# Eight weight loads for the last stage are issued after the last block's ranks instead of after the last attention tile

### Which function is being tuned?

```python
def _route(xf, router_w, correction_bias):
    logits = xf @ router_w.T
    scores = jax.nn.sigmoid(logits)
    sfc = scores + correction_bias[None, :]
    grp = sfc.reshape(T, G, E // G)
    top2, _ = jax.lax.top_k(grp, 2)
    group_scores = top2.sum(-1)
    _, gidx = jax.lax.top_k(group_scores, TOPK_GROUP)
    ...
    _, tidx = jax.lax.top_k(masked, K)
    tw = jnp.take_along_axis(scores, tidx, axis=1)
    tw = tw / (tw.sum(-1, keepdims=True) + 1e-20)
    return (tidx, tw * SCALE)
...
def body(acc, ew):
    wu, wd, c = ew
    return (acc + c[:, None] * (relu2(xf @ wu) @ wd), None)
routed, _ = jax.lax.scan(body, jnp.zeros_like(xf), (up_w, down_w, combine.T))
shared = relu2(xf @ shared_up_w) @ shared_down_w
...
x = x + _L0_ffn_ref(_L0_cond2_ref(x, ...), ...)
```

### What was edited?

SyncE waits for one semaphore more ahead of the eight up-weight loads: that of the PSUM bank from which VectorE copies the last block's ranks (L2103).

```diff
@@ -1469,6 +1469,8 @@
                 sp.dma_start(w_su, up2s).then_inc(route_in, 16)
                 sp.dma_start(w_sd, down2s).then_inc(route_in, 16)
                 sp.wait_ge(tile_done, NT)
+                bank, count = place["R", NB - 1]
+                sp.wait_ge(freed[bank], count)
                 for e in range(0, E2, WCOLS):
                     sp.dma_start(w_up[:, e:e + WCOLS], up2[:, e:e + WCOLS]).then_inc(w_res, 16)
```

### What did one profiled run look like?

The page is one execution under the profiler, slowest core; times in us unless marked ns, Lnnn a source line. Parts: engine busy times, 40 slices in busy tenths (PEclk is TensorE's granted clock), DMA queues, the critical chain, the costliest instruction groups (busy, mean ns, idle before and its releaser), DMA issues. The chain is left out here.

```text
span 1938.6 us, 35191 instructions
## 1 busy us (share of the span) xinstructions
PE 1484.3 (77%) x11884; PEld 1174.9 (61%) x11885; DVE 1090.7 (56%) x2619; ACT 776.8 (40%) x1394; POOL 1004.0 (52%) x938
## 2 busy tenths in 40 slices
PE   6868885899879998898898985137777877777773
PEld 4557783566556776676666753126666767666662
DVE  6545553677755586777767875413232455455445
ACT  3323332556544564555645543113333333333331
POOL 4664545888631125455554566434454555555553
PEclk9989987999998999999999988658888888899886
DMA  9955343699630001111111117463444676676645
GB/s 300 280 189 157 118 145 115 190 289 302 201 109 1 2 9 67 48 56 56 50 61 47 54 64 266 144 193 118 124 133 136 200 222 218 209 218 206 187 144 177
DMA packets 193523, 281.23 MB, mean 145 GB/s; under 512 B 28515, under 2 KB 160240, under 8 KB 190582
## 3 DMA queue, kind: packets, MB, share of 16 engines
q1 hardware_dynamic: 145446, 155.12, 28.1%
q0 software_dynamic: 34560, 84.30, 12.3%
q10 hardware_dynamic: 13392, 40.11, 6.3%
HBM read 137.66 MB, written 152.25 MB: 150 GB/s over the span
## 5 line engine op out<-in xcount | busy, mean ns | idle before, releaser
L2365 POOL DMA_INDIRECT y_rows<-se_ys,se_yidx x320 | 324.9, 1015 | 315.3 <-issue 281.4
L1532 POOL DMA_INDIRECT x_slots<-wide,a_sidx x256 | 257.6, 1006 | 95.1 <-issue 70.7
L2394 PE MATMUL ps<-wide,se_hT 128*128 x640 | 188.4, 447 | 107.4 <-ACT se_hT L2445 90.8
L1519 POOL TENSOR_TENSOR flat<-flat,a_rs 128x512 f32<-128x512 f32 x64 | 70.1, 1096 | 286.2 <-DVE a_rs L2009 284.3
L2394 PEld LDWEIGHTS ps<-wide,se_hT 128*128 128x128 f32 x640 | 137.1, 225 | 132.3 <-issue 112.0
L2425 PE MATMUL ps<-w_up,se_xsT 128*128 x1280 | 171.5, 291 | 5.0 <-issue 4.3
L2425 PEld LDWEIGHTS ps<-w_up,se_xsT 128*128 128x128 f32 x1280 | 161.6, 205 | 12.3 <-issue 11.8
L2511 DVE SCALAR_TENSOR_TENSOR se_h<-ps,se_h 128x512 f32<-128x512 f32 x80 | 55.3, 692 | 201.6 <-ACT se_h L2449 180.7
L1642 PE MATMUL ps<-w_up 128*128 128x256 f32 x448 | 119.7, 418 | 31.6 <-issue 31.2
L2406 PE MATMUL ps<-ident,se_xs 128*128 128x128 f32 x640 | 91.6, 291 | 60.3 <-DMA se_xs<-x_slots 59.3
L2442 ACT COPY se_xsT<-ps 128x512 f32<-128x512 f32 x80 | 47.0, 588 | 223.7 <-PE ps L2406 112.1
(11 more groups left out here) (369 smaller groups left out, 3555.9 us busy)
## 6 DMA issues: line engine op xcount, KB each, us to landing
x_slots<-wide SPq DMA_DIRECT2D x50, 1032.0 KB, 13.8
se_xs<-x_slots SPq DMA_DIRECT2D x80, 516.0 KB
se_got<-y_rows ACTq DMA_DIRECT2D x56, 512.0 KB
wide<-x_slots SPq DMA_DIRECT2D x20, 516.0 KB
e_xr<-in_x SPq DMA_DIRECT2D x16, 512.0 KB
w_up<-in_up SPq DMA_DIRECT2D x8, 1024.0 KB
wide<-in_down SPq DMA_DIRECT2D x5, 1024.0 KB
y_rows<-se_ys,se_yidx POOLq DMA_INDIRECT x320
```

What stands on the lines that cost most here:

```text
L1519: pool.tensor_tensor(pn[:, m % 2].rearrange("p j h k -> p h j k"), sc[:, m % 2, :, :, 0:S], rs[:, m % 2].rearrange("p (h j) -> p h j", h=2 ...
L1532: pool.indirect_dma_start(out=x_slots, out_offset=bass.IndirectOffsetOnAxis(ap=sidx[:, r % 2, t, k_:k_ + 1], axis=0), in_=stage[:, t, k_, ...
L2365: pool.indirect_dma_start(out=y_rows, out_offset=bass.IndirectOffsetOnAxis(ap=yidx[:, (w - 2) % TR, b:b + 1], axis=0), in_=ys[:, (w - 2) % ...
L2394: last = pe.matmul(y_bank(w, side)[:, (b % 2) * D:(b % 2 + 1) * D], hT[:, b, :], w_dn[:, bass.ds(e[b], 1), :].rearrange("p o n -> p (o n)" ...
```

### What were the times without the change?

| | |
|---|---|
| time, median of 3 runs | 1630.26 us (1629.59 to 1636.32) |
| span of the profiled execution | 1938.6 us, mean granted TensorE clock 0.890 |
| the eight up-weight loads (L1473), issued | 1175.81 us, over 4.21 us |
| DMA share 1180 to 1205 us, in 5 us steps | 1.00, 1.03, 1.01, 1.00, 1.01 |
| DMA share 1205 to 1240 us, in 5 us steps | 0.38, 0.29, 0.28, 0.06, 0.02, 0.00, 0.15 |
| DMA share 1245 to 1280 us, in 5 us steps | 0.97, 1.00, 1.03, 1.32, 0.71, 1.03, 0.78 |
| the last block's ranks taken (L2103) | 1225.66 us |
| first down-weight loads (L1480), issued | 1244.09 us |
| first load of the last stage (L2350), issued | 1287.30 us |

### Did it help?

Run time stayed within half a per cent, up by 0.47%.

The changed kernel takes 1638.48 us (median of 20 runs, 1623.1 to 1649.19), the kernel before 1631.82 us (20 runs, 1622.33 to 1646.26); the ratio is 1.0047, with a 95% interval of 1.0024 to 1.0070. The prediction was 1618 us, faster. In a second comparison on another occasion the ratio of the same two kernels was 1.0012 (0.9978 to 1.0045).

What follows compares the result with a forecast made beforehand. GpSimd's sends of the last block, 1.27 us each and idle 17.05 us for VectorE's weights, were taken as the bound. Winning 14 to 17 us less 2, with 14 scaled by 0.84 to 12, gave 1618 us (1607 to 1632, 8 in 10).

Steps and rivals of the forecast that it cites:

- VectorE stops for 18.2 us in the last block because of the loads: Last block's routing: stops of 4.90, 3.63 and 9.64 us, taken for program arriving late over DMA engines the loads fill.
- the forecast of 12 us: Whole kernel: 14 to 17 us won in the profile, less about 2; 14 scaled by 0.84 to 12 us.
- the prediction's own way to a draw: Last block: timed runs stop less than the profiled one, or stops move behind the ranks; within half a per cent 0.28.
- GpSimd's idle of 17.05 us falls to 3 at most: Before GpSimd's first send of the last block: ranks taken at about 1207 instead of 1225.7 us cut its wait for weights.
- A span 19% too long calls for scaling the gain by 0.84: Whole kernel: profiled span 19% above the time, so the 14 us gain read from it counts as 12 us.
- The loads end before the down weights are wanted: After the last block's ranks: the 8 MB cross from about 1207 to 1232 us, ending before the down weights are wanted.
- The way to the other side: Last sends and down weights: ranks stay at 1225.7 us, some 22 us of loads land there, stage 12 us later; slower 0.08.

Runs made afterwards that it cites:

- the loads later still: Against the kernel before: eight up-weight loads wait for the last block's staged weights and all PSUM banks, just ahead of the down-weight loads; 1645.69 us, ratio 1.0062.

### Why was the prediction wrong, and what the change does?

**The cause of the outcome.** There was nothing to win, because the idle time that the prediction wanted to remove, 18.2 us on VectorE and 17.05 us on GpSimd, stood in one disturbed execution of the kernel before and is absent from a second one of ordinary length; and the change moves the eight up-weight loads from a stretch in which they hold nothing up into one where they delay the last stage by 1.6 to 4.0 us. In an undisturbed execution of the kernel before, GpSimd's sends of the last two blocks run back to back at 1.27 us each, and the last one is issued 84.2 us after the last attention tile (all such times count from the instruction that ends this tile's statistics). In the changed kernel it is 83.9 and 84.1 us: whatever VectorE does earlier, GpSimd isn't reached by it. What moves is the landing. With the loads behind the ranks, 6.7 and 8.8 us pass between the issue of the last send and GpSimd's drain, which comes once all sends have landed, in place of 4.7 us, and the last stage begins 96.1 and 98.5 us after the tile in place of 94.5. Adding the eight loads behind the ranks, with those at the end of attention left where they were, gave 99.2 us and 1.0037 (1.0010 to 1.0065) of the time; putting only four of them late gave 95.1 us and 0.9983 (0.9956 to 1.0010).

**How the landing is delayed.** Before, the DMA engines are full (share 1.01 to 1.02) from 5 to 30 us behind the last tile and then lightly used (0.24 to 0.30) for some 15 us until the down weights are issued. In the changed kernel that order is reversed: share 0.07 to 0.30 first, then near 1.0 (0.86 to 1.27) from 30 us after the tile to the last send. Two windows of the changed kernel show both sides (last columns: granted clock, DMA share, GB/s):

```profile
1085.00:1090.00 5.00, 3.50 (x9) 1.23 (x7) 4.55 (x33) 3.89 (x8) 3.85 (x4) 1.00 0.30 106
...
1100.00:1105.00 5.00, 0.21 (x1) 0.00 (x0) 4.76 (x15) 0.00 (x0) 3.78 (x5) 0.98 1.01 416
```

The sends then land late, and VectorE waits 7.5 and 8.1 us for its staging space. In the kernel before (profiled again) that wait was 2.5 us:

```profile
1110.81 0.69 DVE L2165 TENSOR_TENSOR flat<-flat,a_top8s 128x512 f32<-128x512 f32 x1 [2.52 <-DMA x_slots<-wide,a_sidx]
```

So the down weights are issued at 53.4 and 54.2 us in place of 49.2, and they are still crossing when the last sends follow. The Trainium skill, DMA: Bandwidth & Descriptors, section "Issuing engines are not separate DMA queues", says that DMAs started by SyncE, ScalarE and GpSimd end up on the same 16 DMA engines and interleave. The traces agree: with SyncE's loads behind the ranks, the landing of GpSimd's last send is 2 to 4 us longer.

The share alone hides one thing. Behind the down weights, on the same queue, SyncE stores the small table (1.5 KB, in pieces of 4 bytes), and in the microseconds before it lands every trace has a stretch in which the engines stay busy and move little. It lies 65 to 70 us after the tile before, and 75 to 80 us in the changed kernel's second trace:

```profile
1129.56:1134.56 5.00, 0.00 (x0) 0.00 (x0) 0.00 (x0) 0.00 (x0) 3.83 (x4) 0.50 1.16 83
```

```profile
1134.29:1139.29 5.00, 0.00 (x0) 0.00 (x0) 0.00 (x0) 0.00 (x0) 3.80 (x4) 0.50 0.92 80
```

The table lands 72.7 us after the tile before, 75.8 with half of the loads late, 81.8 and 82.4 in the changed kernel and 85.9 with the loads twice, and the time from the last send's issue to the drain rises in the same order: 4.7, 5.2, 6.7, 8.8 and 9.4 us. With the loads later still, where the table lands only after GpSimd's drain has begun, the weights alone go with 7.9 us. No run left the table out, so how much of the delay is this stretch and how much the weights in front of it stays open.

**Step by step.**

- *VectorE stops for 18.2 us in the last block because of the loads.* This step failed, and the forecast of 12 us hung on it. The stops belong to the one execution that was profiled, which spanned 1938.6 us where the timed runs took 1630. In a second profile of the same kernel, with the same loads filling the DMA engines, the three instructions don't stop at all. The first profile had the sign on its face: its chain of waits gives 10% of the span to "another core or an unknown queue" (the second profile none), and such waits stand all over it, also 45 us before the loads are issued and in the last stage, long after them. What disturbed that execution isn't settled. That the timed runs stop less than the profiled one was the prediction's own way to a draw, and that is what happened, with the later start of the last stage on top.
- *GpSimd's idle of 17.05 us falls to 3 at most.* Those 17 us were the same stops seen one engine further on. Undisturbed there are 0.3 us between the two blocks, before and after, so there was nothing to win. Whether the loads at the end of attention cost VectorE anything isn't clear: the ranks come 28.1 to 29.2 us after the tile in the three traces with loads there, and at 26.5, 26.6 and 27.9 us in the three without. GpSimd doesn't need them earlier.
- *A span 19% too long calls for scaling the gain by 0.84.* That was the wrong use of the number. The excess wasn't spread evenly over the work: of 309 us against the second profile, 181 us lie in the last stage, whose chain has some 190 us of such waits, and the gain had been read from waits of the same kind.
- *The loads end before the down weights are wanted.* Not quite. The slowest of the eight takes 28 to 29 us to land, and the down weights are issued some 26 to 27 us after the first of the eight, so the two meet.
- *The way to the other side: loads among the last sends and the down weights push the stage back by some 12 us, to 1642 us.* The prediction gave slower 0.08. The mechanism was right in kind and the size too large: 1.6 and 4.0 us. The loads themselves have landed 61 us after the tile at the latest, 23 us ahead of the last send; what meets the last sends is the down weights, issued 4 to 5 us later than before, and the table behind them.

**The sum, and what stays open.** 0.47% of the time is 7.7 us, and 1.6 to 4.0 us of it are the later start of the last stage. The rest is of the order by which sets of runs differ: the kernel before took 1631.82 us in the first comparison and 1633.0 to 1634.79 us in its three later sets. Time falls by 1.3 us for each 0.001 of mean granted clock, and the 18 runs of the changed kernel that the first ratio counts had a mean of 0.9375 where the kernel before had 0.9385 to 0.9394 in its later runs. In the second set of the changed kernel the clock was 0.9396, and the ratio 1.0012. Whether the change lowers the clock is therefore not shown. The mean also contains the delay itself: TensorE stands at 0.50, that is 1.2 GHz, while it waits for the last stage, so 4 us more of that lower the mean of 1638 us by an estimated 0.001 ((0.94 - 0.50) x 4 / 1638). At equal clock the changed kernel stands 1 to 4 us above the kernel before, which the later start covers. The later start itself rests on one undisturbed trace of the kernel before (94.5 us) and two of the changed one, which differ by 2.4 us; that it comes from the place of the loads is borne out by the runs with the loads added (99.2), later still (100.4) and half late (95.1).

### What carries over to other kernels?

Before reading a row, hold the span of the profiled execution against the timed runs; if it is a fifth longer, or the chain of waits has a share without a releaser, take a second profile before a wait is called a cost. For a transfer that may start early, look at the two stretches it can lie in and ask which has DMA engines to spare and which has someone waiting for a landing: here the loads held nothing up at the end of attention, although they filled the engines, since nobody waited for a landing, and they cost 2 to 4 us where the last sends shared the engines with them. Where one engine sets a steady pace (64 sends of 1.27 us), an earlier finish of the engine ahead of it won nothing here.

### What did the runs show of the hardware that was not expected?

- DMA engines that are full (share 1.01 to 1.02, some 400 GB/s) for 25 us did not stop the instruction stream of VectorE (the last block's ranks came 28.1 to 29.2 us after the tile with the loads there, 26.5 to 27.9 us without), and GpSimd kept issuing an indirect DMA every 1.27 us through it.
- GpSimd's drain at the end of the stage took 5.291 us in every one of these executions, and the last stage began 0.2 to 0.3 us behind it unless SyncE was later.
- With the loads later still, a table of 1.5 KB, issued by SyncE behind 12 MB of weights, landed 38.0 us after its issue and set the start of the stage, while GpSimd's last send, issued 22 us after that table, was in place 7.9 us after its own issue. The Trainium skill, DMA: Bandwidth & Descriptors, section "Queues, rings and completion order", says that each DMA engine takes turns between the queues that have work; a small transfer that stands behind large ones in its own queue, and one that has a queue to itself, fared accordingly here.
